# Output products, merges and one latent slot of a latent-attention kernel moved, two engine programs unrolled

## The diff under test

The eight output products of a pass all run in the pass after it, at steps 2, 5, 6, 10, 13, 18, 21 and 26; before, the first ran at step 30 of the pass itself and the others at steps 2 to 18 of the next. The merges run at steps 29 and 30 instead of 21 and 25. The first output product of a pass waits for the drained merges. The latent outputs of the first pair and second batch have a second place, used in turn, which lies in the buffers `xTh` and `xTl`. The loops over the middle passes of TensorE and ScalarE become straight code; GpSimd keeps its loop. The drain has eight products instead of seven.

```diff
--- before.py
+++ after.py
@@ -86,8 +86,8 @@
         out.append(("HT", s - 4))
     if s in FFN_STEPS and it == 0:
         out.append(("ffn", FFN_STEPS.index(s)))
-    if s in OUT_STEPS and (it or s >= SPI - 2):
-        out.append(("out", NT * (it if s >= SPI - 2 else it - 1) + OUT_STEPS.index(s)))
+    if s in OUT_STEPS and it:
+        out.append(("out", NT * (it - 1) + OUT_STEPS.index(s)))
     if s in M_STEPS:
         out.append(("M", GP * it + M_STEPS.index(s)))
     return out
@@ -95,13 +95,13 @@
 
 AHEAD = 4
 FFN_STEPS = [8, 10, 12, 13, 14, 16, 18, 20]
-OUT_STEPS = [30, 2, 5, 6, 10, 13, 16, 18]
-M_STEPS = [21, 25]
+OUT_STEPS = [2, 5, 6, 10, 13, 18, 21, 26]
+M_STEPS = [29, 30]
 PV_STEPS = [1, 4]
 SWAP = [i ^ 1 for i in range(32)]
 START = [("A", 0), ("q", 0), ("q", 1), ("q", 2), ("q", 3)]
 
-DRAIN = [("out", NT * (NI - 1) + t) for t in range(1, NT)]
+DRAIN = [("out", NT * (NI - 1) + t) for t in range(NT)]
 RING = {}
 for _item in START + [i for it in range(NI) for s in range(SPI) for i in fillers(it, s)] + DRAIN:
     RING[_item] = len(RING)
@@ -219,6 +219,15 @@
         def unit_of(n):
             return n // NQ
 
+        def latent_slot(ob):
+
+            pair, b = ob // B, ob % B
+            j = pair % GP
+            if j == 0 and b == 1 and pair // GP % 2:
+                return OTh2, OTl2
+            c = slice(b * S, (b + 1) * S)
+            return OTh[:, j, c], OTl[:, j, c]
+
         def turned(ob, h):
             return PT[ob % 2 if h == 0 else 2]
 
@@ -259,6 +268,7 @@
         qh = [sb(f"qh{i}", [P, S], f32r) for i in range(4)]
         ql = [sb(f"ql{i}", [P, S], f32r) for i in range(4)]
         OTh, OTl = sb("OTh", [P, GP, B * S], f32r), sb("OTl", [P, GP, B * S], f32r)
+        OTh2, OTl2 = xTh[:, 0, 0:S], xTl[:, 0, 0:S]
         Mh, Ml = sb("Mh", [P, GP, D], f32r), sb("Ml", [P, GP, D], f32r)
 
         sig = [t[:, :] for t in q32 + qs]
@@ -445,12 +455,15 @@
             def out_project(it, ot):
                 g, t = ot // NT, ot % NT
                 dst = ring_slot(it, ("out", ot))
+                if t == 0:
+                    pe.wait_ge(s_drained, W(it, DR["M", GP * g + GP - 1], DPI))
                 if t % NQ == 0:
                     pe.wait_ge(s_o, W(it, OPI * (g + 1) - 1 + t // NQ, OPI))
                 n = 0
                 for j in range(GP):
                     for a, b in three:
-                        mm = pe.matmul(dst[:, :], (OTh, OTl)[a][:, j, t * P:(t + 1) * P], (Mh, Ml)[b][:, j, :],
+                        src = latent_slot((GP * g + j) * B + t // NQ)[a]
+                        mm = pe.matmul(dst[:, :], src[:, t % NQ * P:(t % NQ + 1) * P], (Mh, Ml)[b][:, j, :],
                                        start=(n == 0), stop=(n == 3 * GP - 1))
                         n += 1
                 mm.then_inc(s_full, 1)
@@ -577,11 +590,9 @@
             scores(0, 2)
             for s in range(SPI):
                 step(0, 0, s)
-            with pe.Fori(1, NI - 1) as i:
+            for k in range(1, NI):
                 for s in range(SPI):
-                    step(i, 1, s)
-            for s in range(SPI):
-                step(NI - 1, NI - 1, s)
+                    step(k, k, s)
             for j, (kind, i) in enumerate(DRAIN):
                 if j in (1, 3):
                     times_latents(0, NO - 1, j // 2)
@@ -650,8 +661,7 @@
 
             def high_latent_out(it, ob):
                 act.wait_ge(s_PV, W(it, 2 * ob + 2, 2 * OPI))
-                act.activation(OTh[:, (ob // B) % GP, (ob % B) * S:(ob % B + 1) * S], oBank[:, :], ACT.Copy)\
-                   .then_inc(s_oh, 1)
+                act.activation(latent_slot(ob)[0], oBank[:, :], ACT.Copy).then_inc(s_oh, 1)
 
             def high_rope_weights(it, p):
                 act.wait_ge(s_wa[p % 2], W(it, 16 * PIECES * (p // 2 + 1), 16 * PIECES * GP // 2))
@@ -750,9 +760,10 @@
             high_probs(0, 0)
             for s in range(SPI):
                 step(0, 0, s)
-            with act.Fori(1, NI - 1) as i:
+            for k in range(1, NI - 1):
                 for s in range(SPI):
-                    step(i, 1, s)
+                    step(k, k, s)
+
             def sigmoid(t):
                 act.activation(sig[t], gate[:, t, :], ACT.Sigmoid).then_inc(s_sig, 1)
 
@@ -1071,9 +1082,8 @@
 
             def low_latent_out(it, ob):
                 dve.wait_ge(s_oh, W(it, ob + 1, OPI))
-                j, c = (ob // B) % GP, slice((ob % B) * S, (ob % B + 1) * S)
-                dve.tensor_tensor(OTl[:, j, c], oBank[:, :], OTh[:, j, c].bitcast(f32), ALU.subtract)\
-                   .then_inc(s_o, 1)
+                high, low = latent_slot(ob)
+                dve.tensor_tensor(low, oBank[:, :], high.bitcast(f32), ALU.subtract).then_inc(s_o, 1)
 
             def step(it, k, s):
                 n = SPI * k + s
@@ -1117,8 +1127,9 @@
                 drain(0, item)
                 if j == 2:
                     low_latent_out(0, NO - 1)
-                apply_gate(j)
-                if j == 2:
+                if j >= 1:
+                    apply_gate(j - 1)
+                if j == 3:
                     for t in range(NT - GV, NT):
                         dve.wait_ge(s_sig, t + 1)
                         ins = dve.tensor_tensor(gate[:, t, :], gate[:, t, :], sig[t], ALU.mult)
```

## The computation

```python
x  = L0_attn_x                          # (2, 512, 512)
xn = layernorm(x)
q  = rms_norm(xn @ wq_a.T, q_norm_w) @ wq_b.T        # 32 heads, 128 plain + 64 rotary
kv = xn @ wkv_a.T                                    # 64 latent + 64 rotary
kv_up = rms_norm(kv_c, kv_norm_w) @ wkv_b.T          # per head: k_nope 128, v 128
scores = (q_nope . k_nope + rope(q_pe) . rope(k_pe)) * scale, causal
s  = (softmax(scores) @ v) @ wo.T
g  = silu(xn @ W_base.T + b_base + top2_of_8_lora(xn))
return x + s * g
```

## Baseline

| What | Value |
|---|---|
| median of 3 runs (lowest, highest) | 545.37 us (544.0, 545.98) |
| the profiled execution's own time | 542.91 us |
| its span in the trace | 541.1 us |
| TensorE matmul busy | 476.4 us (88%) |
| TensorE weight load busy | 370.4 us (68%) |
| VectorE busy | 430.2 us (79%) |
| ScalarE busy | 384.8 us (71%) |
| GpSimd busy | 371.1 us (69%) |
| granted TensorE clock, mean | 0.981 |

### Profiler output for the unedited kernel

The page is one execution under the profiler, slowest core; times in us unless marked ns, Lnnn a source line. Parts: engine busy times, 40 slices in busy tenths (PEclk is TensorE's granted clock), DMA queues, the critical chain, the costliest instruction groups (busy, mean ns, idle before and its releaser), DMA issues. The chain is left out here.

```text
span 541.1 us, 11027 instructions
## 1 busy us (share of the span) xinstructions
PE 476.4 (88%) x3088; PEld 370.4 (68%) x3088; DVE 430.2 (79%) x1350; ACT 384.8 (71%) x1049; POOL 371.1 (69%) x316
## 2 busy tenths in 40 slices
PE   4878879997999898989998999899989999999682
PEld 3767667766777676767776777677767776776461
DVE  6897778468888877888788878887888788788786
ACT  3552278457788877887788788877887788888740
POOL 0645737536687867877777787777887787777077
PEclk9999979998999999999999999999999999999897
DMA  7540047626878787868876887687768765897574
GB/s 284 185 124 21 2 82 151 117 57 133 189 130 144 135 186 144 149 124 187 154 151 124 192 155 150 124 184 156 152 115 185 155 129 107 182 151 124 95 198 155
DMA packets 197681, 76.90 MB, mean 142 GB/s; under 512 B 172816, under 2 KB 189840, under 8 KB 197520
## 3 DMA queue, kind: packets, MB, share of 16 engines
q1 hardware_dynamic: 197216, 75.54, 66.7%
q10 hardware_dynamic: 432, 1.00, 0.5%
HBM read 24.60 MB, written 2.10 MB: 49 GB/s over the span
## 5 line engine op out<-in xcount | busy, mean ns | idle before, releaser
L685 ACT ACTIVATE probsHL<-bank,rinv 128x128 f16<-128x128 f32 (+3 forms) x256 | 134.9, 527 | 61.9 <-DVE rinv L1070 47.4
L1062 DVE SCALAR_TENSOR_TENSOR probsHL<-bank,rinv,probsHL 128x128 f16<-128x128 f32 (+3 forms) x256 | 139.6, 545 | 43.0 <-ACT probsHL L685 39.8
L818 POOL TENSOR_TENSOR ql<-q,qh 128x512 fp32r<-128x512 f32 x64 | 82.4, 1287 | 87.4 <-ACT qh L668 87.3
L1054 DVE CUSTOM_DVE_ANT_0 bank<-bank,mask 128x128 f32<-128x128 f32 (+3 forms) x256 | 125.6, 491 | 20.3 <-PE bank L506 20.1
L674 ACT ACTIVATE bank<-bank,nmax 128x128 f32<-128x128 f32 (+3 forms) x256 | 128.1, 501 | 8.5 <-DVE nmax L1054 7.9
L506 PE MATMUL bank<-kTh,qh 128*128 128x128 f32 (+3 forms) x256 | 98.2, 384 | 28.3 <-DVE probsHL L1062 25.9
L506 PEld LDWEIGHTS bank<-kTh,qh 128*128 128x128 f32 x256 | 48.5, 190 | 68.8 <-DVE probsHL L1062 47.7
L792 POOL TENSOR_TENSOR q<-q,CQ 64x512 f32<-64x512 f32 x60 | 77.0, 1283 | 24.0 <-DMA qs<-q 19.3
L506 PE MATMUL bank<-kTl,qh 128*128 128x128 f32 (+3 forms) x256 | 83.3, 325 | 0.0
L506 PE MATMUL bank<-kTh,ql 128*128 128x128 f32 (+3 forms) x256 | 83.3, 325 | 0.0
L795 POOL TENSOR_TENSOR q<-q,qs 64x512 f32<-64x512 f32 x60 | 76.6, 1277 | 4.7
(11 more groups left out here) (122 smaller groups left out, 876.1 us busy)
## 6 DMA issues: line engine op xcount, KB each, us to landing
Wbuf<-in_wp SPq DMA_DIRECT2D x64, 144.0 KB, 3.1
qs<-q SPq DMA_DIRECT2D x120, 64.0 KB, 2.4
Wbuf<-in_wp SPq DMA_DIRECT2D x64, 112.0 KB, 2.9
xin<-in_x SPq DMA_DIRECT2D x8, 256.0 KB, 4.7
probsT<-probsHL SPq DMA_TRANSPOSE x128, 4.0
Wbuf<-in_x SPq DMA_DIRECT2D x1, 2048.0 KB, 10.0
out<-acc SPq DMA_DIRECT2D x8, 256.0 KB, 2.0
Wbuf<-in_wb SPq DMA_DIRECT2D x1, 1024.0 KB, 9.9
```

The lines of the kernel that those rows point to most:

```text
L685: act.activation(PN[n // 2 % 4][:, f:f + w], sBank[n % 4][:, 0:w], ACT.Identity, scale=rinv[:, n // 2 % 4, n % 2:n % 2 + 1]).then_inc(s_ph, 1)
L818: pool.tensor_tensor(ql[u % 4][:, :], q32[u % AHEAD][:, :], qh[u % 4][:, :].bitcast(f32), ALU.subtract)\
L1054: dve.tensor_tensor_reduce(sBank[n % 4][:, 0:w], sBank[n % 4][:, 0:w], mask[:, S - w:S], 1.0, -MASKED, ALU.add, ALU.min, nmax[:, n % 8:n % ...
L1062: dve.scalar_tensor_tensor(out=dst[:, f + w:f + 2 * w], in0=sBank[n % 4][:, 0:w], scalar=rinv[:, n // 2 % 4, n % 2:n % 2 + 1], in1=dst[:, ...
```

## On the chip

Slower: a run takes 1.2% more time than it did.

The changed kernel takes 550.79 us (median of 18 runs, 546.76 to 554.64); the kernel before takes 543.85 us in the same comparison (18 runs). The ratio is 1.0119, with a 95% interval of 1.0095 to 1.0143: slower by 1.2%. Ratios are given throughout as the comparison over all executions gives them; the quotient of two medians can differ from them by 0.1 to 0.2%. They leave out executions over 1.5% above the fastest of their kernel, which were two of the ten of the kernel with the sigmoids last and none elsewhere (its median of 544.31 us counts them; without them it is 543.4 us). On another chip, later, it was 548.06 against 542.34 us, ratio 1.0117 (1.0067 to 1.0167). The execution in the profile is one of the longer ones, 553.73 us with a span of 551.9 us, so its trace shows the loss somewhat enlarged.

The account below looks back on a forecast made before the run. TensorE was taken to set the pace; one output product moved into its idle late steps gains 0.9 us in seven passes, 6.3 us, with unrolling and the end at nothing: 545.4 less 6.3 is 539.1, predicted 539.2 us, between 533.5 and 545.5.

Parts of the forecast that it names:

- nothing is lost: At the end, the first drained product waits about 2 us for the last merge; TensorE still finishes some 5 us early.
- Straight code priced at nothing: Unrolling the middle passes of TensorE and ScalarE costs nothing, since waits put down to issue are 0.2 us there.
- The strongest way to the other side: Instruction loads of longer straight programs hold TensorE and ScalarE 0.8 us in each of six passes: 550 us; slower 0.13.
- The gain from the moved product: One output product, about 1.45 us, moves from steps 1-18 into idle steps 19-31: 0.9 us in each of seven passes.

## Looking back

### Why the prediction was wrong

The forecast was 539.2 us, faster; the changed kernel took 550.79 us against 543.85 us of the kernel before, 1.2% slower. (The sum also started 1.5 us too high, from the median of three executions, 545.4 us.) The main cause of the loss is a pair of side effects of moving the merges (the products of value and output weights) to steps 29 and 30 of a pass. One is that the loads of the next merge weights moved with them in SyncE's queue; the other is that TensorE's last products came to wait on a merge which ScalarE copies late. With both taken away and all else kept, the kernel went from a ratio of about 1.0118 (the mean of its two comparisons) to 0.9970: from 1.2% slower to 0.3% faster, 540.9 against 542.2 us.

By ratios to the kernel before, each percent being 5.4 us, one path through the parts is this: straight code of TensorE and ScalarE +3.8 us (put alone into the kernel before: 546.6 against 542.7 us), the new places with the two side effects taken away -5.5 us, the two side effects about +8 us. Each part is measured from the end of the one before it, so that they must sum to the measured 6.4 us, and by the intervals each is known to about 2 us. Not every combination was run, and on another path the parts may be shared out otherwise.

**The end: "nothing is lost".** This step failed. The forecast had the first drained product (one of the output products behind the last step) wait about 2 us for the last merge, and TensorE finish 5 us before it was needed. The product waited 5.29 us, because ScalarE copies that merge only behind the load of the sigmoid table (1.28 us) and two sigmoids (1.15 us). Behind that idle stretch the granted clock of TensorE was 0.51 from 524.5 to 531 us, which is its lower level of 1.2 GHz, and 512-column matmuls took 0.63 instead of 0.39 us. The chain that ended last moved from the load of x to TensorE, and the part behind the last probabilities grew from 26.9 to 31.1 us. With all sigmoids behind the last merge the wait was 2.99 us and that part was 27.8 us, with the chain on the load of x again. The clock did not fall there, but it did behind the same wait of 2.99 us in the kernel with both side effects away, where that part was 28.1 us; so the lower clock is no sure follower of the wait, and its share of the loss is not known.

**What was left out: the weights that follow a merge.** Moving the merges moves their loads, which the forecast did not speak of and so put at nothing. SyncE fetches the next weights five steps behind a merge, so eight pieces now fell on steps 2 to 6 of the next pass, in front of the transfer that exchanges the rotary rows of the step-7 query: it was issued 4.2 us behind the copy of that query instead of 0.9 us in the same pass of the kernel before. ScalarE then stood 2.4 us at step 13, with the softmax behind it, and TensorE 2.1 us at the scores of step 16. TensorE had such a stop, of 1.4 to 2.3 us, in all seven passes after the first, and behind three of them its granted clock was about 0.5, 13.7 us in all, which adds to the loss in that profile. With the loads put at later steps, and nothing else altered, the ratio fell from 1.0118 to 1.0040, 4.2 us. The kernel before has the same kind of stop, smaller and at steps 5 to 11; crowding its loads in the same way moved the stop and cost nothing that could be measured (1.0018, interval 0.9987 to 1.0048). A reading that fits both is that the crowded loads ate a gain that the new places could have given; no run tests that by itself.

**Straight code priced at nothing.** This step failed too. The forecast took the 0.2 us of issue waits in the loop as the price of any code, while it was that of a loop that fetches none: in the kernel before TensorE loads no code between 187 and 481 us. With TensorE alone straight in the kernel before it loaded 16 KB every 20 us or so, had 1.9 us more of stops with nothing to wait for, and the time rose by 3.5 us. The strongest way to the other side had named this, at 0.8 us in each of six passes; measured over all it is nearer 0.6 us a pass, and the stops seen account for about half. The rest goes with longer waits for late queries and was not explained further. In the changed kernel itself, which is straight as well, TensorE's stops of this kind were 0.2 us from 150 to 460 us, and 0.5 us in its profile on the other chip; so the 3.8 us are what straight code costs with the old places, and its share in the changed kernel is not shown.

**The gain from the moved product.** The forecast said that one output product of about 1.45 us, moved from early steps into idle late ones, gives 0.9 us in each of seven passes, 6.3 us. With both side effects away the changed kernel is 5.5 us faster than the kernel before with straight code, and its six middle passes are shorter by 0.7 us each (54.7 against 55.4 us). That the size comes near is in part luck, for the idle time did not go where the forecast had it go. The wait of about 0.8 us a pass for the latent outputs at step 30 went, but waits for the drained merge and its weights took more than its place (7.9 against 4.2 us over 310 us), and the wait for the scores' banks fell from 17.4 to 8.6 us only where the loads had been moved too: with the new places alone it was 17.2 us. What the moved product gives by itself is not shown. An estimate that leaves the loads crowded on both sides adds the straight code and the crowded loads of the kernel before (0.71% and 0.18%) and compares the changed kernel with the sigmoids last (0.15%); it gives about 4 us, uncertain by 3 us.

The Trainium skill, in "Runtime: NRT & Kernel Launch", section "Instruction fetch mechanics", says that a long straight program is streamed in block by block with its cost mostly hidden, and that a taken branch outside the held pages must wait for its target. The traces agree with the second: in a loop of two passes ScalarE stopped 3.3 us at each turn back, while TensorE's loop of one pass in the kernel before ran without any code load. "Mostly hidden" is borne out only in part: with TensorE straight, 15 loads between 190 and 480 us came with four stops of 2.1 us in all, and the kernel was slower by 0.6%.

### What to carry to other kernels

When a piece of work is moved, list what is triggered by it on every other queue (here the loads that follow a merge, and the in-order copy by ScalarE) and look what stands in line behind each; the idle time of the engine that does the work is half the question. Ask too whether the stop that this makes is followed by a lower clock. At the end of a kernel, look at the order of the last instructions of the engine that you make something new wait on, and keep a table load behind whatever TensorE still needs. A loop that loads no code at its turns was not slower here than straight code but 0.6% faster; unroll only where the trace shows a stop at the turn.

### What the runs showed of the hardware

- A loop of one pass on TensorE, some seven hundred matmuls and weight loads, ran six times with no load of its code; a loop of two passes on ScalarE stopped it 3.3 us at each of its two turns back. Straight code of TensorE came in loads of 16 KB, 15 of them from 190 to 480 us.
- Idle time and clock: behind the wait of 5.29 us at the end the granted clock was 0.51 for 6.5 us. Behind a wait of 2.99 us at the same place the matmuls kept their 0.39 us in the kernel with the sigmoids last and took 0.63 us in the one with the loads later as well. Behind stops of 1.4 to 2.3 us in the middle passes the clock fell in some cases (after 2.30, 2.11 and 1.44 us) and not in others (after 1.97, 1.59 and 1.45 us), so the length of the wait alone does not tell. The changed kernel's end (stretch, its length, busy PE, PEld, DVE, ACT, POOL, granted clock, DMA share, GB/s):

```profile
524.50:531.00 6.50, 6.37 (x24) 4.62 (x25) 0.71 (x2) 2.36 (x5) 5.67 (x5) 0.51 0.88 264
```

- Issuing a piece of the merge or absorbed weights kept SyncE 0.3 to 1.5 us and a transposing transfer 1.2 to 2.7 us in the changed kernel; seven weight pieces and two transposes between two exchanges were enough to issue the exchange of a query 4.2 us behind its copy.
